# Diagonal blocks by DMA from a DRAM copy of the tiles, and an earlier turn of the second, third and fourth tile

### What does this kernel compute?

```python
e = jnp.stack([tbl_f[ids[:, f]] for f in range(24)], axis=1)      # (2048, 24, 16)
Xk, outs = e, []
for W in (W0, W1, W2):                                            # 64 outputs each
    Wr = W.reshape(24, Xk.shape[1], 64)
    Xk = jnp.einsum('bfd,bhd,fho->bod', e, Xk, Wr)
    outs.append(Xk.sum(axis=2))
h = jnp.concatenate(outs + [dense_ctx], axis=1)                   # (2048, 208)
h = jnp.maximum(h @ W_top1 + b_top1, 0.0)                         # 512
h = jnp.maximum(h @ W_top2 + b_top2, 0.0)                         # 256
return h @ W_top3
```

### What was edited?

- TensorE's `collect_x0t` and ScalarE's `diagonals` are gone. ScalarE instead copies each gathered tile once in another order into `emb_t` (`turn_emb`), a DMA stores it in DRAM (`store_emb_t`), and for each slot eight DMAs (`load_diag`) put its numbers into the places of `diag`, in pieces of 24 numbers (96 bytes), 128 pieces in a DMA. VectorE zeroes `diag` once at the start. `gram_of` waits for these DMAs (`diag_in`).
- The second tile is split and turned inside slot 0, and the first sum of block 2 is made there too. The sums of block 2 go to `pair` (the PSUM of `misc`), `ring[0]` and `pair` in turn.
- VectorE splits tiles 2 and 3 behind the sixth product of their slots (2 and 4) instead of the eighth.

```diff
         stored = sem("stored")
 
         LAST = SLOTS - 1
+
+        x0_rows = bass.AP(x["x0_rows"].tensor, 0, [[D * F, B], [1, D * F]])
+
+        def diags_of(q):
+
+            return 16 * 2 * CB * (q // 2 + 1)
 
         def gathers_of(t):
 
...
                         sp.dma_start(x1w[:, p % 2, h, k * BLK:(k + 1) * BLK], rows.unsqueeze(1).broadcast_to([HG, FG, BLK]))\
                           .then_inc(x1w_in[p % 2][h], 16)
 
+            def store_emb_t(t):
+
+                sp.wait_ge(emb_t_done, t + 1)
+                sp.dma_start(x0_rows[t * TB:(t + 1) * TB, :], emb_t[:, :, :].rearrange("p d f -> p (d f)")).then_inc(emb_t_stored, 16)
+
+            def load_diag(q):
+
+                sp.wait_ge(emb_t_stored, 16 * (q // 2 + 1))
+                if q < 2:
+                    sp.wait_ge(pads_zeroed, 3)
+                else:
+                    sp.wait_ge(gram_ready, q - 1)
+                rows = x0_rows[q * SB:(q + 1) * SB, :].rearrange("(c r b) (d f) -> r b d c f", r=2, b=CB, f=F)
+                for r in range(2):
+                    for b in range(CB):
+                        sp.dma_start(diag[64 * r + b:64 * r + 64:CB, q % 2, :, b, 1:1 + F], rows[r, b]).then_inc(diag_in[q % 2], 16)
+
             for p in range(SLOTS):
                 load_x1w(p)
+                if p == 1:
+                    store_emb_t(0)
+                    store_emb_t(1)
+                if p >= 1:
+                    load_diag(p - 1)
+                if p % 2 == 1 and 3 <= p < SLOTS - 1:
+                    store_emb_t((p + 1) // 2)
+            load_diag(LAST)
             sp.wait_ge(y_done, 2 * NB)
             for k in range(2):
                 sp.dma_start(x["out"].rearrange("(n k c) a -> k a n c", k=2, c=256)[k], y[H * k:H * k + 1, :, :]).then_inc(stored, 16)
...
                 pool.wait_ge(ids_in[min(t, 1)], 16)
                 if t >= 2:
                     pool.wait_ge(lo_done, t - 1)
+                    pool.wait_ge(emb_t_done, t - 1)
                 for f in range(F):
                     nc.gpsimd.indirect_dma_start(
                         out=emb[:, t % 2, f, :], out_offset=None, in_=x["tables"][f],
...
                 act.wait_ge(sums_ready, 3 * p + c + 1)
                 if c == 0 and p > 0:
                     act.wait_ge(x1_ready, p)
-                nc.scalar.activation(squares[:, c, :], ring[b][0:ONE].rearrange("p k c -> p (k c)"), ACT.Square)\
+                sums = (pair if b is None else ring[b])[0:ONE]
+                nc.scalar.activation(squares[:, c, :], sums.rearrange("p k c -> p (k c)"), ACT.Square)\
                     .then_inc(squared, 1)
 
             def copy_x1(p):
...
                     act.wait_ge(gram_ready, q)
                 nc.scalar.activation(x2t[:, :, :, :].rearrange("p g k o -> p (g k o)"), misc[1][:, :], copy).then_inc(x2t_copied, 1)
 
-            def diagonals(q):
-
-                act.wait_ge(x0t_ready, q + 1)
-                if q >= 2:
-                    act.wait_ge(gram_ready, q - 1)
-                for b in range(CB):
-                    last = nc.scalar.activation(diag[:, q % 2, :, b, 1:1 + F].rearrange("p (k g) f -> p k g f", k=2),
-                                                misc[0][:, 0:CH * F].rearrange("p (g k f) -> p k g f", k=2, f=F),
-                                                copy, scale=own_row[:, b:b + 1])
-                last.then_inc(diag_done, 1)
+            def turn_emb(t):
+
+                act.wait_ge(gathered[t % 2], gathers_of(t))
+                if t >= 1:
+                    act.wait_ge(emb_t_stored, 16 * t)
+                nc.scalar.activation(emb_t[:, :, :], emb[:, t % 2].rearrange("p f d -> p d f"), copy).then_inc(emb_t_done, 1)
 
             def copy_gram(q, part):
 
...
                     square(p, 0, n % 2)
                 if q >= 1:
                     copy_x2t(q - 1)
-                diagonals(q)
                 if q == 0:
                     split_hi(1)
+                    turn_emb(1)
                 if t is not None and t <= 4:
                     split_hi(t)
+                    turn_emb(t)
                 if q >= 9 and q % 8 == 1:
                     hidden1(nb, 0, n % 2)
                 if q >= 9 and q % 8 == 3:
...
                     copy_sum1(q // 8 - 1)
                 if q % 2 == 0 and q >= 6 and q // 2 + 2 < TILES:
                     split_hi(q // 2 + 2)
-
-            def sums_at_once(p, b):
-
-                for c in range(3):
-                    square(p, c, b)
-                copy_x1(p)
+                    turn_emb(q // 2 + 2)
 
             act.wait_ge(pairs_turned, 1)
             act.wait_ge(pads_zeroed, 5)
...
                 for c in range(3):
                     square(p, c, (3 * p + c) % 2)
                 copy_x1(p)
+            turn_emb(0)
             for q in range(SLOTS):
                 slot(q)
                 if q == 0:
                     copy_turned(1)
-                    sums_at_once(2, 0)
+                    square(2, 0, None)
+                    square(2, 1, 0)
+                    square(2, 2, None)
+                    copy_x1(2)
             copy_x2(LAST)
             copy_x2t(LAST)
             copy_sum1(NB - 1)
...
                     product(q, s)
                     if s == 3 and t is not None and t > 4:
                         split_lo(t)
-                    if s == 7 and t is not None and t <= 4:
+                    if s == 5 and t is not None and t <= 4:
                         split_lo(t)
-                    if s == 7 and q + 1 < SLOTS:
+                    if s == 7 and q == 0:
+                        split_lo(1)
+                    if s == (7 if q > 0 else 11) and q + 1 < SLOTS:
                         sum_x1(q + 1)
-                    if s == 11 and q == 0:
-                        split_lo(1)
 
             nc.vector.memset(parts[:, :, 2 * F:64].bitcast(F32), 0.0).then_inc(pads_zeroed, 1)
             nc.vector.memset(mix[:, :, :], 0.0).then_inc(pads_zeroed, 1)
-            nc.vector.memset(collect[:, :, :].bitcast(F32), 0.0).then_inc(pads_zeroed, 1)
+            nc.vector.memset(diag[:, :, :, :, :], 0.0).then_inc(pads_zeroed, 1)
             for k in range(2):
                 nc.vector.memset(x0p[64 * k + 32:64 * k + 64].bitcast(F32), 0.0).then_inc(pads_zeroed, 1)
             dve.wait_ge(ident_in, 16)
...
                         nc.vector.tensor_tensor(picked[:, k, :], field[:, 0:F], field[:, first:first + F], ALU.add)
             for f in range(FGS):
                 nc.vector.tensor_copy(wide[:, f, :].rearrange("p (h f) -> p h f", f=FG),
-                                      field[:, f * FG:(f + 1) * FG].unsqueeze(1).broadcast_to([128, HG, FG]))
-            nc.vector.tensor_copy(collect[0:64, 0, :], field[0:64, 0:F])
-            nc.vector.tensor_copy(collect[64:128, 1, :], field[64:128, 0:F]).then_inc(picks_done, 1)
+                                      field[:, f * FG:(f + 1) * FG].unsqueeze(1).broadcast_to([128, HG, FG])).then_inc(picks_done, 1)
             nc.vector.tensor_reduce(own_row[:, :], ident[:, :].rearrange("p (d b) -> p b d", b=CB), AX.X, ALU.add)\
                 .then_inc(ones_done, 1)
             dve.wait_ge(w0_in, 48)
...
 
             def add_pairs(p, c, b):
 
+                sums = pair if b is None else ring[b]
                 for k in range(2):
                     rows = slice(64 * k, 64 * k + TURNED)
-                    m = nc.tensor.matmul(ring[b][0:ONE, k, :], pair_sums[rows, c, :], x0p[rows, p // 2 % 2, p % 2, :], start=True, stop=True)
+                    m = nc.tensor.matmul(sums[0:ONE, k, :], pair_sums[rows, c, :], x0p[rows, p // 2 % 2, p % 2, :], start=True, stop=True)
                 m.then_inc(sums_ready, 1)
 
             def layer1(p, c):
...
                                          start=s == 0, stop=s == STEPS - 1)
                 m.then_inc(contracted, 1)
 
-            def collect_x0t(q):
-
-                for g in range(G):
-                    m = nc.tensor.matmul(misc[0][:, g * 2 * F:(g + 1) * 2 * F], x0p[:, q // 2 % 2, q % 2, g * 128:(g + 1) * 128],
-                                         collect[:, :, :].rearrange("p k f -> p (k f)"), start=True, stop=True)
-                m.then_inc(x0t_ready, 1)
-
             def turn_x2(q):
 
                 pe.wait_ge(x2_copied, q + 1)
...
             def gram_of(q):
 
                 width = CB * GF
+                pe.wait_ge(diag_in[q % 2], diags_of(q))
                 for c in range(CH):
                     for part in range(2):
                         rows = slice(64 * part, 64 * part + 64)
...
                     if q >= 2:
                         pe.wait_ge(gram_copied, 2 * q - 2)
                     turn_x2(q - 1)
-                if q >= GP + 1 and q % GP == 1:
-                    pe.wait_ge(z12_copied, q // GP)
-                collect_x0t(q)
                 contract(q, 2)
                 contract(q, 3)
                 if plain:
...
                 if plain:
```

(39 more changed lines are left out.)

### What does the profiler show before the change?

The page is one execution under the profiler, slowest core; times in us unless marked ns, Lnnn a source line. Parts: engine busy times, 40 slices in busy tenths (PEclk is TensorE's granted clock), DMA queues, the critical chain, the costliest instruction groups (busy, mean ns, idle before and its releaser), DMA issues.

```text
span 745.6 us, 12958 instructions
## 1 busy us (share of the span) xinstructions
PE 683.3 (92%) x5297; PEld 281.7 (38%) x5297; DVE 494.3 (66%) x468; ACT 336.3 (45%) x598; POOL 363.9 (49%) x388
## 2 busy tenths in 40 slices
PE   1368798989999999999999999999999999999977
PEld 0112243334434443444344434344344343344342
DVE  4006487785788568487888568477887567578920
ACT  1051445455455464445454554536553644544332
POOL 6777777767777572725756472726665000000000
PEclk9986899999999999999999999999999999999999
DMA  7038264655666526356656536266566546256400
GB/s 128 6 53 175 29 131 100 125 115 116 122 124 121 115 40 131 74 117 117 121 118 120 118 62 131 50 117 119 119 119 119 113 81 127 32 106 121 102 2 0
DMA packets 56584, 73.42 MB, mean 98 GB/s; under 512 B 16741, under 2 KB 23533, under 8 KB 56509
## 3 DMA queue, kind: packets, MB, share of 16 engines
q1 hardware_dynamic: 44237, 69.42, 47.1%
q0 software_dynamic: 12288, 3.17, 3.2%
HBM read 5.43 MB, written 0.01 MB: 7 GB/s over the span
## 4 chain that ended last, share of the span: by engine, by line
PE 86%; ACT 4%; POOL 3%; DVE 3%; issue 2%; DMA 1%; SPq 1%; ACTq 0%; DVEq 0%
PE acc L544 44%; PE acc L534 11%; PE ring L520 5%; PE misc L569 5%; PE ring L596 4%; PE ring L527 3%; PE misc L578 3%; POOL emb L206 3%; PE misc L559 2%; DVE prod L436 2%; PE ring L587 2%; PE misc L511 2%; PE ring L588 2%; PE misc L551 1%; SPq L188 1%
## 5 line engine op out<-in xcount | busy, mean ns | idle before, releaser
L436 DVE TENSOR_TENSOR prod<-ring,x1w 128x1024 f32<-128x1024 f32 x384 | 443.0, 1216 | 160.0 <-PE ring L520 148.8
L206 POOL DMA_INDIRECT emb<-in_table,idx x384 | 363.7, 947 | 207.8 <-issue 113.8
L544 PE MATMUL acc<-prod,w 128*64 128x512 f32 x1536 | 370.9, 608 | 7.2 <-DVE prod L436 5.1
L243 ACT ACTIVATE squares<-ring 120x1024 f32<-120x1024 f32 x96 | 98.1, 1024 | 182.9 <-PE ring L527 182.9
L544 PEld LDWEIGHTS acc<-prod,w 128*64 128x64 f32 x1536 | 97.7, 137 | 193.2 <-issue 133.5
L534 PE MATMUL acc<-squares,w 120*64 120x512 f32 x384 | 100.5, 612 | 1.2 <-ACT squares L243 1.2
L286 ACT ACTIVATE gram<-misc 128x416 f32<-128x416 f32 x64 | 55.6, 928 | 15.0 <-PE misc L569 13.9
L234 ACT ACTIVATE x0p<-misc 48x256 fp32r<-48x256 f32 x128 | 48.5, 379 | 21.7 <-PE misc L511 20.5
L527 PE MATMUL ring<-x0p,pair_sums 48*120 48x512 f32 x192 | 40.8, 423 | 11.2 <-ACT x0p L234 6.6
L520 PE MATMUL ring<-x0p,wide 48*128 48x512 f32 x192 | 48.3, 500 | 0.0
L253 ACT ACTIVATE x<-acc 128x512 f32<-128x512 f32 x32 | 19.2, 599 | 63.9 <-PE acc L534 63.9
(11 more groups left out here) (55 smaller groups left out, 269.9 us busy)
## 6 DMA issues: line engine op xcount, KB each, us to landing
x1w<-x SPq DMA_DIRECT2D x256, 256.0 KB, 5.2
emb<-in_table,idx POOLq DMA_INDIRECT x384, 2.4
wt<-in_wt SPq DMA_DIRECT2D x1, 512.0 KB, 6.0
w<-in_w SPq DMA_DIRECT2D x1, 384.0 KB, 4.1
w<-in_w SPq DMA_DIRECT2D x2, 192.0 KB, 4.9
wt1a<-in_wt SPq DMA_DIRECT2D x1, 256.0 KB, 5.1
idx<-in_ids SPq DMA_DIRECT2D x1, 180.0 KB, 3.2
wt1b<-in_wt SPq DMA_DIRECT2D x1, 128.0 KB, 5.0
```

Of the source, the lines that this page charges most:

```text
L206: nc.gpsimd.indirect_dma_start(out=emb[:, t % 2, f, :], out_offset=None, in_=x["tables"][f], in_offset=bass.IndirectOffsetOnAxis(ap=idx[:, ...
L243: nc.scalar.activation(squares[:, c, :], ring[b][0:ONE].rearrange("p k c -> p (k c)"), ACT.Square)\
L436: nc.vector.tensor_tensor(prod[:, (STEPS * q + s) % NZ, :], ring[n % 2].rearrange("p k c -> p (k c)"), x1w[:, q % 2, h, :], ALU.mult).then ...
L544: m = nc.tensor.matmul(acc[q % 2][H * k:H * k + H, :], w1[:, h * FGS + f, :], z[:, k * BLK:(k + 1) * BLK], start=s == 0, stop=s == STEPS - 1)
```

### How fast was the old version?

| | before |
|---|---|
| time, median of 3 runs | 745.21 us |
| the profiled execution's own time | 747.39 us |
| its span in the profile | 745.6 us |
| TensorE (PE) busy | 683.3 us, 92% |
| VectorE (DVE) busy | 494.3 us, 66% |
| ScalarE (ACT) busy | 336.3 us, 45% |
| GpSimd (POOL) busy | 363.9 us, 49% |
| DMA moved | 73.42 MB in 56584 packets |
| mean granted TensorE clock | 0.978 |

### Faster or slower?

Change in run time: +2.1%.

| | before | after |
|---|---|---|
| median | 745.56 us (745.15 to 746.04, 4 runs) | 767.88 us (759.49 to 772.45, 4 runs) |
| ratio | | 1.0213, 95% interval 1.0166 to 1.0259 |
| the profiled execution: time, span | 747.39 us, 745.6 us | 772.45 us, 770.6 us |
| mean granted clock of it | 0.978 | 0.959 |

The kernel became slower.

What follows compares the result with a forecast made beforehand. The prediction took TensorE to bound the kernel, busy for the whole 19.6 us of a steady stretch. Its terms summed as 745.2 - 12.2 - 8 - 1 = 724 us, with a range of 717 to 734 us.

Steps and rivals of the forecast that it cites:

- The DMA price: Eight transfers a slot of 128 pieces of 96 bytes: 2 us a slot at 31 ns, 8.1 us at 127 ns, inside the slot.
- Latency is hidden: In every slot, the loads of `diag` are asked for a slot ahead, so their latency was claimed to cost nothing.
- The 8 us behind slot 0: Between slots 0 and 1, moving tile 1's turn, copies and first sum into slot 0 leaves 4.5 of 12.6 us.
- 1 for the earlier splits: In slots 2 and 4, the earlier split takes away perhaps 1 us of waits.
- The 12.2 us for the removed products: TensorE's collecting products leave every slot: 31 x 0.36 us in steady slots plus 1.05 us in slot 0.
- The way to a slower kernel: Pieces at 150 ns or more: queues need 20.2 us a slot against 19.2, loads late, about 754 us; slower: chance 0.07.

### Why was the prediction wrong?

The main cause: ScalarE's copy of each tile into the single buffer `emb_t` waits for the store of the tile before, and that store stands on SyncE's in-order queue behind eight broadcast loads and eight loads of `diag`, some 19 us of issues in slots of 17 to 27 us. With a second buffer for `emb_t`, and nothing else changed, the kernel took 735.79 us, 26 us below the 761.4 us that stand for the change (the mean of its two shorter times).

- **The DMA price was sized on the wrong resource.** The prediction counted the small pieces on the 16 DMA engines and found 2 to 8 us a slot, hidden. There the price was lower still: 20 ns a packet were measured, 793 / 16 / 32 = 1.5 us per slot. But each of the eight loads also takes SyncE's queue some 0.8 us to issue. The queue, busy 11 to 12 us a slot before, became busy 18 to 19 us, and its waits for ScalarE's copy of x1, which are its slack, fell from 304.1 to 115.7 us. The prediction never summed it.
- **"Latency is hidden" overlooked a new wait.** It was said of the loads, asked for a slot ahead, and was true of them. The store in front of them has a waiter nobody counted: the next copy on ScalarE, ahead of the copy of x2 for which TensorE waits. The price of that in the steady slots comes from the traced execution of the change (772.45 us), set against the trace of a kernel with one buffer but only one of the eight loads of `diag` (742.81 us). The stretches that end with the delayed turns of x2, in slots 7, 11, 15, 19, 23 and 27, last 15.9 us longer in all. The stretches behind five of these six waits last 11.4 us longer at granted clocks of 0.86 to 0.94; behind the one in slot 11 the clock stayed full. One more stretch, in slot 9, lasts 1.7 us longer at 0.94, as it does with two buffers.
- **The 8 us behind slot 0 were right and were lost.** The early turn alone, on the kernel before, took 737.02 us against 746.19, 9.2 us less, where 8 for the start and 1 for the earlier splits were forecast. In the change the copies of tile 1 stand behind the same buffer: the store of tile 0 waits on the queue for sixteen broadcast loads (23 us), so slot 1 began at 93.07 us, later than the 90.15 us of before. With two buffers it began at 82.35 us.
- **The 12.2 us for the removed products were too much.** An undisturbed slot fell by 0.35 us, as read. But in slots 9, 13, 17, 21 and 25 TensorE waited for ScalarE's copy of x2 just there: in slot 9 the wait grew from 0.74 to 1.48 us, with a copy into `emb_t` of 0.86 us ahead of it, and nothing was gained. With one buffer and one load of eight, the kernel took 7.8 us less than before between the turn of x2 in slot 1 and the last one, 1.3 us of it beyond the 0.35 in the slots of the earlier splits. The other seven loads took nearly all of that back: with all loads and two buffers the same span is 1.1 us shorter than before, and this kernel's 735.79 us is only 1.2 us below the 737.02 us of the early turn alone.
- **The way to a slower kernel** that was named, pieces of 150 ns or more saturating the DMA engines for 754 us, was the wrong one, though it came near the time.

The Trainium skill, page DMA: Bandwidth & Descriptors, section Anatomy of one DMA, says, in its account of the GpSimd path, that DMA engines do not wait on semaphores, and that any such wait takes place on the issuing sequencer before dispatch. The trace of SyncE's queue agrees: the waits stand on the queue itself, 115.7 us of them for ScalarE's copy of x1, and what is behind them or behind other issues waits too, as the store of tile 0, ready at 55.8 us and issued at 72.72 us. The same page of the Trainium skill, section Rules for kernel authors, says that spreading DMAs over issuing engines only saves the sequencers' issue time. With the store issued by ScalarE the kernel took 742.1 us in place of 761.4, with the same bytes moved. What counted there was less the 0.6 us of issue saved on SyncE than that the store no longer stood behind 19 us of other issues.

### What carries over to other kernels?

A DMA queue is an in-order engine with a budget of its own: add up its issue time per stage as for any engine, and compare it with the shortest stage, not the mean. Where a buffer is freed by a DMA, ask what stands ahead of that DMA on its queue and who waits for the buffer. A second buffer (26 us here) or another queue for the store (19 us) helps; putting the store ahead of the bulk loads on its own queue was not tried. Look for the place where two cheap things meet: here the loads cost 2.8 us and the buffer 9.2 us alone, and 28.5 us together. And where a change has two parts, run each alone: here one gave 9.2 us, and the other added about 1 us to it even with its flaw mended.

### What did the runs show of the hardware?

A queue's issue of a transfer of 12 KB took 0.60 us in the median, and one of 256 KB 1.44 us, though the first has a twentieth of the bytes; both have 128 rows or pieces. Whether these times are the queue's own or back-pressure from the DMA engines was not separated.

Small pieces were cheap: 96-byte pieces from DRAM, with the stores, added 20 ns of DMA engine time per packet, against 127 ns on average for the packets of before on the same queue, 1.6 KB each.

A wait of TensorE of 2 to 3 us was mostly, not always, followed by products at half speed. In the trace of the change (start, us, engine, line, work, idle before):

```profile
301.97 0.63 PE L581 MATMUL misc<-ident,x 128*128 128x128 f32 x4 [2.12 <-ACT x L294]
302.52 1.94 PE L573 MATMUL acc<-prod,w 128*64 128x512 f32 x8
...
387.19 1.08 PE L581 MATMUL misc<-ident,x 128*128 128x128 f32 x4 [3.29 <-ACT x L294]
388.21 3.68 PE L573 MATMUL acc<-prod,w 128*64 128x512 f32 x8
```

Behind 3.29 us of idling the next eight contracting products took 3.68 us, behind 2.12 us of it 1.94 us, as in undisturbed slots. Behind the other four waits of 1.88 to 3.10 us they took 2.94 to 3.68 us, and behind one of 1.48 us 3.14 us. Where the clock fell, the stretch behind the wait lasted 1.6 to 3.4 us longer, 0.6 to 1.2 times the wait. What decides whether it falls was not taken apart.
